# A two-part transformer kernel: new order of work in the local-attention layers, feed-forward banks dealt anew, weight loads issued later

**Profiler page.** The page is one execution under the profiler, slowest core; times in us unless marked ns, Lnnn a source line. Parts: engine busy times, 40 slices in busy tenths (PEclk is TensorE's granted clock), DMA queues, the critical chain, the costliest instruction groups (busy, mean ns, idle before and its releaser), DMA issues.

```text
span 1614.5 us, 28445 instructions
## 1 busy us (share of the span) xinstructions
PE 1427.6 (88%) x10974; PEld 604.5 (37%) x10974; DVE 1191.5 (74%) x1442; ACT 1130.5 (70%) x1973; POOL 547.7 (34%) x476
## 2 busy tenths in 40 slices
PE   6679999999999999985668999999999999999975
PEld 3212222222222222221235555555555555555542
DVE  4579999999999999951646666776676777666643
ACT  3518888888888888885635676666676766666743
POOL 3303000000000000001166656565656565666610
PEclk9859999999999999997979999999999999999987
DMA  3961111111111110003110111111111111110101
GB/s 102 268 207 34 34 34 34 34 34 35 34 34 34 34 34 15 15 15 91 46 33 21 34 28 34 28 34 28 27 28 34 28 34 28 31 30 21 28 7 46
DMA packets 50320, 70.77 MB, mean 44 GB/s; under 512 B 10339, under 2 KB 21773, under 8 KB 50061
## 3 DMA queue, kind: packets, MB, share of 16 engines
q1 hardware_dynamic: 50189, 68.98, 16.2%
HBM read 24.26 MB, written 23.07 MB: 29 GB/s over the span
## 4 chain that ended last, share of the span: by engine, by line
PE 34%; ACT 8%; issue 4%; DVE 2%; POOL 2%; POOLq 0%; DMA 0%; SPq 0%; ACTq 0%; DVEq 0%
PE ps_qk L1094 5%; PE ps_turn L1088 4%; PE ps_a L1174 3%; PE ps_sim L1153 3%; PE ps_turn L1139 3%; PE ps_turn L1106 3%; PE ps_a L1210 3%; PE ps_sim L1125 2%; PE ps_turn L1165 2%; ACT q_t L1293 2%; ACT L1346 1%; ACT k_t L1292 1%; PE ps_b L1195 1%; PE ps_a L1195 1%; ACT probs_t L1303 1%
## 5 line engine op out<-in xcount | busy, mean ns | idle before, releaser
L611 DVE TENSOR_REDUCE row_max<-ps_max 128x1 f32<-128x1024 f32 x512 | 602.9, 1219 | 33.1 <-PE ps_max L646 28.6
L583 ACT ACTIVATE probs<-ps_score 128x512 f32<-128x512 f32 x1024 | 528.6, 604 | 85.5 <-PE ps_score L673 85.3
L646 PE MATMUL ps_max<-k_stack,q_stack 48*128 48x512 bf16 x1024 | 351.3, 398 | 11.8 <-PEq L85 7.2
L673 PE MATMUL ps_score<-q_stack,k_stack 51*128 51x512 bf16 x1024 | 309.4, 384 | 33.1 <-ACT probs L583 24.6
L687 PE MATMUL ps_out<-probs,v_slots 128*16 128x512 f32 x2048 | 272.5, 599 | 0.0
L1534 POOL TENSOR_TENSOR turned<-unit,table 128x1024 f32<-128x1024 f32 x64 | 151.0, 2359 | 294.3 <-DVE unit L1414 294.3
L673 PEld LDWEIGHTS ps_score<-q_stack,k_stack 51*128 51x128 bf16 x1024 | 76.3, 94 | 358.4 <-ACT probs L583 317.2
L507 POOL TENSOR_TENSOR max_parts<-zeros,row_max 128x16 bf16<-128x16 f32 x32 | 7.4, 230 | 576.7 <-DVE row_max L611 576.7
L1538 POOL TENSOR_TENSOR turn_sin<-unit,table 128x512 f32<-128x512 f32 x128 | 159.9, 1271 | 0.0
L1542 POOL TENSOR_TENSOR turned<-turned,turn_sin 128x1024 f32<-128x1024 f32 x64 | 150.9, 2358 | 5.0
L1394 DVE TENSOR_REDUCE norms<-f_squares 128x16 f32<-128x1024 f32 x64 | 77.9, 1217 | 68.8 <-ACT f_squares L1276 68.8
(11 more groups left out here) (163 smaller groups left out, 2059.5 us busy)
## 6 DMA issues: line engine op xcount, KB each, us to landing
v_mix<-v_aug SPq DMA_DIRECT2D x128, 130.0 KB, 2.3
part_rows<-qk_parts SPq DMA_DIRECT2D x48, 256.0 KB, 6.4
head_rows<-head_out SPq DMA_DIRECT2D x32, 256.0 KB, 2.1
q_stack<-part_rows SPq DMA_DIRECT2D x32, 192.0 KB, 3.7
k_stack<-part_rows SPq DMA_DIRECT2D x32, 192.0 KB, 4.5
x_tok<-in_L_attn_x_dram SPq DMA_DIRECT2D x8, 256.0 KB, 3.1
q_stack<-max_rows SPq DMA_DIRECT2D x128, 3.0 KB
numer<-head_rows SPq DMA_DIRECT2D x4, 512.0 KB, 4.8
```

Source lines behind the costliest of these rows:

```text
L583: nc.scalar.activation(probs[:, n % RING, h], ps_score[slot % BANKS][:, :], ACT.Exp, scale=ATT_SCALE).then_inc(bank_read, 1)
L611: nc.vector.tensor_reduce(row_max[:, c, q, h:h + 1], ps_max[k % 2][:, :, :].rearrange("p a k -> p (a k)"), AX.X, ALU.max).then_inc(max_tak ...
L646: mm = nc.tensor.matmul(ps_max[k % 2][:, half, :], t["q_stack"][rows, 2 * j + pair, q * P:(q + 1) * P], t["k_stack"][rows, 2 * j + pair, h ...
L673: nc.tensor.matmul(ps_score[slot % BANKS][:, :], t["k_stack"][rows, 2 * j + pair, k * P:(k + 1) * P], t["q_stack"][rows, 2 * j + pair, c * ...
```

**Old kernel.**

- time, median of 3 runs: 1615.88 us (1614.25 to 1615.93)
- the profiled execution, its own time: 1616.27 us
- the profiled execution, its span: 1614.5 us
- busy over the span: PE / DVE / ACT / POOL: 1427.6 / 1191.5 / 1130.5 / 547.7 us
- busy in 1100 to 1200 us: PE / DVE / ACT / POOL: 91.94 / 69.64 / 67.81 / 60.09 us
- granted clock of PE in 1100 to 1200 us / 70 to 120 us: 1.00 / 0.50 to 0.52
- chain that ended last, share of the span: PE 34%, ACT 8%, issue 4%, DVE 2%, POOL 2%

**Computes.**

```python
h = layernorm(x) * (1 + ca) + sa
x = x + ga * attn(h)                       # 16 heads of width 8, 4 x 1024 tokens, full softmax
h = layernorm(x) * (1 + cb) + sb
x = x + gb * ffn(h)                        # two of the layers below

def _layer(x, wqkv, qs, ksc, wo, lg, lb, w1, b1, w2, b2):
    h = shift_token(x)                     # half of the channels come from the token before
    q, k, v = split(h @ wqkv)              # 8 heads of width 64
    q, k = l2norm(q) * qs, l2norm(k) * ksc
    q, k = rotary_xpos(q, k)
    o = local_attention(q, k, v)           # windows of 64, own and previous window
    x = x + o @ wo
    h = shift_token(x)
    h = (h - mean(h)) / sqrt(var(h) + 1e-05) * lg + lb
    a, g = split(h @ w1 + b1)              # 341 each
    return x + (a * gelu(g, approximate=False)) @ w2 + b2
```

**Change tried.** The weight loads of the local layers are issued after the rows of the first heads' maxima and the next head group's first rows are placed, and GpSimd builds the tables from them one head group later. In the local layers the work within a slot has a new order on every engine. `turn_qk` comes one slot after the projection instead of two, and last among the tile's work in the slot. The copy of the turned q and k has a semaphore for each half, k first. The gate and linear parts of the feed-forward use other banks, one of them a half of `ps_turn`, and each has semaphores of its own. The Gelu set is loaded by an explicit instruction ahead of the k and q copies and two gate copies; the Exp and Ln set is loaded behind the copy of the turned probabilities. The amount of arithmetic stays as it was.

```diff
@@ -445,8 +446,6 @@
             save_parts(sp, t, B - 1)
 
             sp.wait_ge(t["parts_saved"], SAVE_INC * B)
-            for dst, src in LOADS:
-                sp.dma_start(dst, src, allow_slow_non_contiguous=True).then_inc(loaded, 16)
 
             def place_rows(g, j, c):
 
@@ -476,6 +475,9 @@
                     place_rows(g, j, 1)
                     if not final:
                         place_rows(g + 1, (j + 1) % NG, 0)
+                    if first and j == 0:
+                        for dst, src in LOADS:
+                            sp.dma_start(dst, src, allow_slow_non_contiguous=True).then_inc(loaded, 16)
                     place_out(b, g, j, 0)
                     if not last:
...
@@ -521,23 +523,23 @@
             for c in range(2):
                 negative_parts(0, c)
 
-            pool.wait_ge(loaded, 16 * len(LOADS))
-            nc.gpsimd.tensor_copy(t["masks"][:, :, :].rearrange("p a k -> p (a k)"), masks_in[:, :]
-                                  ).then_inc(table_ready, 1)
...
             def batch(b, last):
                 for j in range(NG):
                     g = NG * b + j
                     if not (last and j == NG - 1):
                         for c in range(2):
                             negative_parts(g + 1, c)
+                    if b == 0 and j == 1:
+                        pool.wait_ge(loaded, 16 * len(LOADS))
+                        nc.gpsimd.tensor_copy(t["masks"][:, :, :].rearrange("p a k -> p (a k)"), masks_in[:, :]
+                                              ).then_inc(table_ready, 1)
...
@@ -959,8 +961,10 @@
         ps_sim = ctx.enter_context(nc.psum_tensor("ps_sim", [P, 2, 512], F32))
         ps_a = ctx.enter_context(nc.psum_tensor("ps_a", [P, CH], F32))
         ps_b = ctx.enter_context(nc.psum_tensor("ps_b", [P, CH], F32))
-        ps_o, ps_v = ps_turn[:, 0:INNER], ps_turn[:, INNER:]
-        ps_gate, ps_linear = (ps_a, ps_b, ps_a), (ps_b, ps_a, ps_b)
+        ps_t0, ps_t1 = ps_turn[:, 0:INNER], ps_turn[:, INNER:]
+        ps_o, ps_v = ps_t0, ps_t1
+        ps_out, ps_cen, ps_var, ps_down = ps_b[:, :], ps_b[:, :], ps_a[:, :], ps_a[:, :]
+        ps_gate, ps_linear = (ps_b[:, :], ps_t1, ps_a[:, :]), (ps_a[:, :], ps_a[:, :], ps_b[:, :])
...
-        SLOTS = range(-1, TILES + 8)
-        TAIL = TILES + 1
+        SLOTS = range(-13, TILES + 8)
+        DRAIN = min(NCH, 8 - 2)
 
         totals = squares[:, :].rearrange("p (i n) -> p i n", i=2)
         rows = unit[:, 0, :].rearrange("p (i n) -> p i n", i=2)
...
@@ -1054,21 +1059,25 @@
                 if l:
                     sp.wait_ge(x_out, c - (NCH - 1))
                 after(sp, qk_done, TPC * (c - 1))
+                after(sp, v_done, TPC * (c - 1))
                 for lo in (0, 64):
                     first = par * CH + (lo == 0)
                     sp.dma_start(shifted[lo:lo + 64, c % 2, :], src[lo:lo + 64, b, first:first + CH]
                                  ).then_inc(shift_ready[c % 2], 16)
 
-            shift(0)
-            for n in range(TILES):
-                if n % TPC == 1 and n // TPC + 1 < CHUNKS:
-                    shift(n // TPC + 1)
+            def mix_values(n):
                 i, ahead = n % V_RING, (n + 1) % V_RING
                 sp.wait_ge(v_kept, n + 1)
                 after(sp, values_done, n + 2 - V_RING)
                 after(sp, v_mixed[n % 2], 32 * (n // 2))
                 for dst, src in ((v_mix[0:64, ahead], v_aug[64:P, i]), (v_mix[64:P, i], v_aug[0:64, i])):
                     sp.dma_start(dst, src).then_inc(v_mixed[n % 2], 16)
+
+            for s in SLOTS:
+                if tile(s, -2) is not None:
+                    mix_values(tile(s, -2))
+                if chunk(s, -6) is not None:
+                    shift(chunk(s, -6))
             for m in range(NCH):
                 sp.wait_ge(o_kept, m + 1)
...
             def project_v(n):
...
-                after(pe, turn_kept, n - 1)
-                if n == 1:
-                    pe.wait_ge(v_kept, 1)
+                after(pe, k_kept, n - 1)
+                if n < 2:
+                    after(pe, gate_kept[1], (n - 6) // TPC)
...
             def project_out(c):
                 l = place(c)[0]
                 pe.wait_ge(heads_kept, TPC * c + TPC)
-                after(pe, x_out, c)
+                after(pe, hidden_ready[2], c)
+                if c < 1:
+                    after(pe, mid_squared, c)
+                    after(pe, mid_normed, c)
+                    after(pe, gate_kept[0], c)
+                    after(pe, mid_ready, c)
                 for k in range(4):
-                    mm = nc.tensor.matmul(ps_a[:, :], wout[:, l, k, :], heads_t[:, k, :],
+                    mm = nc.tensor.matmul(ps_out, wout[:, l, k, :], heads_t[:, k, :],
                                           start=(k == 0), stop=(k == 3))
...
             pe.wait_ge(cleared, 7)
             for s in SLOTS:
-                if tile(s, 2) is not None:
-                    turn_qk(tile(s, 2))
-                if chunk(s, 8) is not None:
-                    project_out(chunk(s, 8))
-                if chunk(s, 9) is not None:
-                    variance(chunk(s, 9))
-                if chunk(s, 10) is not None:
-                    gate(chunk(s, 10), 2)
-                if chunk(s, 11) is not None:
-                    linear(chunk(s, 11), 1)
                 if tile(s, 0) is not None:
                     project_v(tile(s, 0))
                 if tile(s, 2) is not None:
                     similarity(tile(s, 2))
                 if tile(s, 3) is not None:
                     turn_probs(tile(s, 3))
-                if chunk(s, 11) is not None:
-                    linear(chunk(s, 11), 2)
                 if tile(s, 0) is not None:
                     project_qk(tile(s, 0))
-                if chunk(s, 9) is not None:
-                    gate(chunk(s, 9), 0)
+                if chunk(s, 10) is not None:
+                    linear1(chunk(s, 10))
                 if chunk(s, 8) is not None:
                     centre(chunk(s, 8))
+                if tile(s, 4) is not None:
+                    turn_heads(tile(s, 4))
+                if chunk(s, 9) is not None:
+                    gate1(chunk(s, 9))
+                if tile(s, 3) is not None:
+                    weigh_values(tile(s, 3))
+                if chunk(s, 10) is not None:
+                    linear2(chunk(s, 10))
+                if chunk(s, 9) is not None:
+                    gate0(chunk(s, 9))
                 if chunk(s, 11) is not None:
                     project_down(chunk(s, 11))
+                if tile(s, 1) is not None:
+                    turn_qk(tile(s, 1))
+                if chunk(s, 7) is not None:
+                    project_out(chunk(s, 7))
+                if chunk(s, 8) is not None:
+                    variance(chunk(s, 8))
+                if chunk(s, 9) is not None:
+                    gate2(chunk(s, 9))
                 if chunk(s, 10) is not None:
-                    linear(chunk(s, 10), 0)
-                if tile(s, 4) is not None:
-                    turn_heads(tile(s, 4))
-                if tile(s, 3) is not None:
-                    weigh_values(tile(s, 3))
-                if chunk(s, 9) is not None:
-                    gate(chunk(s, 9), 1)
-                if s > TAIL:
-                    turn_rows(s - TAIL - 1)
-            for m in range(SLOTS[-1] - TAIL, NCH):
+                    linear0(chunk(s, 10))
+                if s >= TILES + 2 and (s - TILES - 2) < DRAIN:
+                    turn_rows(s - TILES - 2)
+            for m in range(DRAIN, NCH):
                 turn_rows(m)
 
         @block.scalar
...
-            def keep_qk(n):
+            def keep_k(n):
                 i = n % TPB
                 act.wait_ge(turn_done, n + 1)
                 after(act, sim_done, n - 1)
-                src = ps_turn[:, :].rearrange("p (w a k) -> p w a k", w=2, a=4)
-                nc.scalar.activation(k_t[:, :, WINDOW + P * i:WINDOW + P * (i + 1)], src[:, 1], ACT.Copy)
-                nc.scalar.activation(q_t[:, n % 2], src[:, 0], ACT.Copy).then_inc(turn_kept, 1)
+                nc.scalar.activation(k_t[:, :, WINDOW + P * i:WINDOW + P * (i + 1)],
+                                     ps_t1.rearrange("p (a k) -> p a k", a=4), ACT.Copy).then_inc(k_kept, 1)
+
+            def keep_q(n):
+                act.wait_ge(turn_done, n + 1)
+                after(act, sim_done, n - 1)
+                nc.scalar.activation(q_t[:, n % 2], ps_t0.rearrange("p (a k) -> p a k", a=4), ACT.Copy
+                                     ).then_inc(q_kept, 1)
 
             def exponentials(n):
...
+            def load_gelu(c):
+                nc.scalar.preload_act_table_set(GELU_SET)
 
             def gelu(c):
                 width = HCH[2][1]
-                act.wait_ge(gate_kept, 3 * c + 3)
+                for k in range(3):
+                    act.wait_ge(gate_kept[k], c + 1)
```

(180 more changed lines are left out.)

119 lines of the change are left out of this document (60 added, 59 removed).

**Estimate beforehand.** The prediction took TensorE as the fullest engine of the local layers, not continuously fed because it waits for ScalarE. It summed 1616 - 37 (local layers) - 7 (full attention) = 1572 us, range 1553 to 1597 us.

**Outcome.** The edit saved 3.0% of the run time.

The kernel after takes 1567.82 us (median of 4 runs, 1565.21 to 1568.39) against 1615.91 us before (4 runs). The ratio is 0.970, with a 95% interval of 0.9683 to 0.9717: 48 us or 3.0% faster.

What follows compares the result with a forecast made beforehand.

Steps and rivals of the forecast that it cites:

- The sum: Whole kernel: 1616 us less 37 us in the local layers and 7 us in the full attention, 1572 us.
- The steady layers: Local layers: waits of TensorE removed less new ones, about 2.3 us won per chunk, 16 x 2.3 = 37 us.
- 4.5 us of idle TensorE per chunk: Local layers: estimated true idle time of TensorE before the change, 70 us in 16 chunks.
- the waits for the copies of q and of the probabilities: Local layers: TensorE's two waits for ScalarE, 49.5 us in sum, expected to go nearly entirely.
- some 2 us of new waits: Local layers, slots with the variance root and with both loads: late v copy holds the probabilities' turning, 2 us per chunk.
- The full attention, the term that failed: Full attention: first scores' wait of 8.6 us goes, moved loads give back 1 to 2 us; gain 7 us.
- the 1 to 2 us given back: Full attention: moved weight loads delay the second rows of the next group, costing 1 to 2 us.
- The way to end slower: Local layers: q and k turned one slot after projection; 1 us missed per tile adds 64 us, about 1636 us; slower: 0.05.

**Why the prediction was right, and which terms were not.**

**The main cause.** The kernel got 48 us faster (1615.91 to 1567.82 us) because TensorE, the fullest engine of the local layers, waits much less for ScalarE's copies: from 810 to 1490 us it waited 46.4 us for the copies of the probabilities and of q before, and waits 18.2 us for those of k and v after. Four tiles take 43.87 us instead of 46.45 us with the same work. The larger part is the place of the two activation table loads. With both put directly around the Gelus in the new kernel, ahead of the copy of the probabilities, it took 1592.54 us, 25 us more, and TensorE waited 1.49 us for that copy in each such slot. With only the two loads moved in the old kernel it took 1595.11 us, 20 us less. The second part is that the projection of v waits for the copy of k alone: with both halves waited for again the new kernel took 1582.85 us, 15 us more (18 us by the ratios to the kernel before of each comparison). Undone one at a time, the two are worth 25 + 15 = 40 us of the 48; that the two losses add up was not tried.

**The sum was right, partly by luck.** Predicted were 1572 us and measured 1567.82 us. Cut at the same events, the traces give 36.5 us for the steady local layers, 11.5 us for the drain at their end (from the last squaring of a q and k projection on) and 0.2 us for all before them. The prediction had 37 us, nothing and 7 us: a term that failed and a term that was missing offset each other.

**The steady layers, right in mechanism and net size.** The prediction took 4.5 us of idle TensorE per chunk (four tiles), expected the waits for the copies of q and of the probabilities to go nearly entirely, and set some 2 us of new waits against them: 2.3 us won per chunk, as it wrote (4.5 less 2 would be 2.5). The first to the last squaring spans 63 tiles, 15.75 chunks, and 36.5 / 15.75 = 2.3 us. But both parts of the term were too large. Of 46.4 us of the two old waits, from 810 to 1490 us, 9.4 us are left, a fifth. The new wait that it named, the turning of the probabilities behind a late copy of v, is there in the slot with the root of the variance with 0.63 us, and in the slot with the two table loads it is not there: 8.8 us in that window, 0.6 us per chunk where some 2 us were expected. That the errors cancel is luck as well. In the slot with the Gelu load the v projection waits 0.23 us for the k copy. The Trainium skill, page "ScalarE: Activation LUTs", section "Table sets: the hidden batching unit", says that cheap functions such as copy are in every table set. The trace agrees: copies of k, q, v and the probabilities run between the Gelu load and the next one, with no other load among them.

**The full attention, the term that failed.** The prediction let the move of the weight loads (behind the rows of the first maxima instead of ahead of them) win 8.6 us at the first scores and give back "1 to 2 us". The first half came true: the first score started 8.9 us earlier. But 8.5 us of it were gone at the last score. SyncE, whose queue issues these transfers, issued loads from 143 to 161 us in one go and placed the next rows at 164 us, and the scores waited 6.5 us for them. With the loads put back in their old place the kernel took 1565.32 us, so the move was worth nothing that can be measured. With the loads issued in four parts that wait was gone, the last score came at 734.6 instead of 740.4 us, and the kernel took 1561.82 us. So the step that failed is the 1 to 2 us given back: 8.5 us were. No row of before stood behind that figure. Stores and stack refills that the loads had held back came next and took another 3 us to issue, so the rows went out 5 us late, and the DMA engines were busy at a share of 0.79 when they were to be moved. How the 6.5 us split between the late issue and the full DMA engines was not tried.

**The end of the local layers, missing from the sum.** After the last squaring the pipeline drains and no further tile's work fills TensorE, so the chains of the last chunks show in the time. This drain took 84.7 us before and 73.2 us after, and the prediction had no term for it. The place of the table loads is about half of it: with only the two loads moved in the old kernel the drain took 79.7 us, 5.0 us less, and with both put back around the Gelus in the new kernel 79.5 us, 6.3 us more; with the v projection waiting for both copies again it stayed at 73.8 us. Chain of waits of before and then of after, pieces in order of time (start, duration, what):

```profile
1560.47 0.61 ACT hidden L1345
1561.11 1.28 ACT L1346
1562.40 1.03 ACT probs_t L1303
...
1594.64 1.25 issue
...
1600.37 5.49 PE ps_a L1210 x6
```

```profile
1520.68 0.61 ACT hidden L1415
1521.30 0.92 ACT probs_t L1368
...
1546.61 0.54 ACT L1408
...
1553.96 2.83 PE ps_a L1270 x6
```

In before the load of the Exp and Ln set (`ACT L1346`, 1.28 us) stands between the Gelu of the last chunk but one and the last copy of the probabilities; in after the copy follows the Gelu at once. The Gelu load of the last chunk is in the chain of before with its whole length (the piece called issue of 1.25 us, after the gate copies), in that of after with 0.54 us (`ACT L1408`). The last down projection took 5.49 us in before and 2.83 us in after. The granted clock was 0.62 at 1598 to 1607 us of before and 1.00 at 1553 to 1560 us of after. That is 2.7 us of the 11.5. Over the whole drain TensorE was busy 58.1 us before and 52.3 us after with nearly the same matmuls (359 and 358), at a mean granted clock of 0.83 and 0.95. These are cuts of one trace each; how the clock and the rest of the order share what the loads do not explain is read from the traces, not shown by a run.

**The way to end slower, ruled out.** The prediction named the turning of q and k one slot after their projection, with too little slack left for the rotation on GpSimd. It was a misreading of the order: last in one slot and first in the next one are the same place in the cycle, so the slack there did not shrink by a slot. From 810 to 1490 us TensorE waited for GpSimd 5 times in after, 10.9 us in all, against 6 times and 8.1 us before.

**What is left open.** The small edits did not add up from the other side. In the old kernel the moved table loads gave 20 us and the wait for the k copy alone 8 us more, where they are worth 25 and 15 us in the new one; waits for GpSimd's rotation and for the copy of v took the place of those removed. With the copy of one gate part moved out of the way as well it took 1585.61 us, and the wait moved on to the copy of the heads (14.8 us). Its drain, 73.7 us, is that of the new kernel by then; 17.3 us are missing in the steady layers. So some 18 us need more of the new order than these three edits. Which move in it is needed was not isolated; that the gate matmul ahead of the weighing of the values and the linear matmul behind it do it is argued from the timelines only.

**What to carry to other kernels.**

An activation table load is movable work: keep it from standing ahead of a copy that the bottleneck engine waits for, and check that between a load and the functions of its set only copies and the like stand, which run under either set. When such a wait is taken out, look for the next one within the same slot before you multiply; one edit here gave 8 us in one order and 15 us in another. A block of DMA issues that is moved off one wait has to fit, with the issues behind it, into the slack of the place that it moves to; in four parts it did, in one it did not. And give the end of a pipeline a term of its own in the sum: here it was 11.5 of 48 us.

**What the runs showed of the hardware.**

The switch of a table set cost 1.28 us, and no further gap shows: in the kernel after the load started at 1125.08 us and the next copy at 1126.37 us, and the load at 1131.48 us was followed by the squaring at 1132.77 us. The Trainium skill, page "ScalarE: Activation LUTs", section "What ACT_TABLE_LOAD costs", gives about 1283 ns for the load, with which the trace agrees, and about 1380 ns for a drain, which these rows do not show.

A single pause of TensorE in the full attention came with a fall of its clock. In the kernel after, TensorE stood still for 6.5 us, up to 171.45 us, because the rows for the next scores came late. Windows of after, busy us and instructions of PE, PEld, DVE, ACT and POOL, granted clock, DMA share, GB/s:

```profile
140.00:160.00 20.00, 19.29 (x138) 4.66 (x138) 19.16 (x17) 17.64 (x35) 1.46 (x6) 1.00 0.71 220
160.00:180.00 20.00, 13.14 (x84) 2.45 (x80) 11.80 (x10) 10.92 (x21) 0.00 (x0) 0.83 0.31 78
180.00:200.00 20.00, 19.29 (x136) 4.50 (x133) 19.03 (x18) 17.82 (x35) 1.12 (x5) 1.00 0.24 67
```

From 169 to 176 us the granted clock was 0.51, about the level of 1.2 GHz, and from 176 us on it was 1.00, the level of 2.4 GHz. It had been 1.00 from 160 to 169 us, so it fell during the pause and stayed low for some 4 us after it. The score matmuls took 0.60 us right after the pause and 0.38 us ahead of it. In the kernel with the loads issued in four parts, which has no such pause, the clock was 1.00 from 160 to 180 us. VectorE, the fullest engine here besides TensorE, was busy 7.4 us less in those 20 us than in the 20 us before; that is more than the pause of 6.5 us.
